# Windowed attention on 64-row matmuls, with exp applied while leaving PSUM and new instruction orders

**Profile.** The page is one execution under the profiler, slowest core; times in us unless marked ns, Lnnn a source line. Parts: engine busy times, 40 slices in busy tenths (PEclk is TensorE's granted clock), DMA queues, the critical chain, the costliest instruction groups (busy, mean ns, idle before and its releaser), DMA issues.

```text
span 460.2 us, 14767 instructions; the slowest of 8 cores (457.9 to 460.2 us)
## 1 busy us (share of the span) xinstructions
PE 429.6 (93%) x5275; PEld 357.2 (78%) x5275; DVE 411.5 (89%) x958; ACT 398.0 (87%) x746; POOL 314.6 (68%) x349
## 2 busy tenths in 40 slices
PE   3687789999999999999999999999999999999984
PEld 1354567878987888888888897888888888888863
DVE  2898899999998999999999999999999999999634
ACT  3764478999989999999999999999999999999961
POOL 2594777976586886497796488778579767665400
PEclk9999799999999999999999999999999999999999
DMA  4704331534331536033338125236306312311300
GB/s 102 253 0 145 82 88 48 138 94 163 64 96 43 137 94 204 26 94 85 103 84 227 36 61 163 61 101 175 82 21 172 86 34 60 95 39 45 95 4 23
DMA packets 22456, 42.84 MB, mean 93 GB/s; under 512 B 4976, under 2 KB 8176, under 8 KB 21744
## 3 DMA queue, kind: packets, MB, share of 16 engines
q1 hardware_dynamic: 22384, 41.90, 33.3%
HBM read 17.65 MB, written 0.26 MB: 39 GB/s over the span
## 4 chain that ended last, share of the span: by engine, by line
PE 78%; ACT 5%; issue 5%; POOL 4%; DVE 4%; DMA 2%; SPq 1%; POOLq 0%; ACTq 0%; DVEq 0%
PE b_sim L573 10%; PE b_pv L626 9%; PE b_proj L642 9%; PE b_proj L602 8%; PE b_c L602 5%; PE b_o L602 4%; PE b_o L589 3%; PE b_o L591 3%; PE b_o L590 3%; PE b_c L666 3%; PE b_o L675 3%; PE b_proj L589 2%; PE b_o L666 2%; PE b_proj L591 2%; PE b_proj L590 2%
## 5 line engine op out<-in xcount | busy, mean ns | idle before, releaser
L902 POOL TENSOR_TENSOR qn<-ropec,ropes 128x512 f32<-128x512 f32 x96 | 122.6, 1285 | 6.5 <-DVE ropes L1090 6.3
L907 POOL TENSOR_TENSOR qn<-qn,rinv 128x512 f32<-128x512 f32 x96 | 98.4, 1044 | 9.0 <-DVE rinv L968 8.8
L1096 DVE TENSOR_REDUCE ss<-sq 128x8 f32<-128x512 f32 x96 | 64.4, 676 | 0.4 <-ACT sq L764 0.2
L926 POOL TENSOR_TENSOR xs_lo<-XS,xs_hi 128x128 fp32r<-128x128 f32 x24 | 11.0, 460 | 64.2 <-ACT xs_hi L759 64.1
L852 POOL TENSOR_TENSOR wqkv_lo<-wqkv,wqkv_hi 128x512 fp32r<-128x512 f32 x36 | 46.5, 1295 | 10.1 <-ACT wqkv_hi L724 10.1
L573 PE MATMUL b_sim<-kpair,qT 128*32 128x128 f32 x1536 | 51.9, 275 | 1.0 <-issue 0.7
L626 PE MATMUL b_pv<-vpair,PT 128*32 128x130 f32 x1536 | 52.5, 276 | 0.2 <-ACT PT L803 0.2
L626 PEld LDWEIGHTS b_pv<-vpair,PT 128*32 128x32 f32 x1536 | 39.5, 108 | 12.2 <-issue 12.0
L642 PE MATMUL b_proj<-OT,wo 128*128 128x128 f32 x384 | 47.1, 276 | 0.1
L573 PEld LDWEIGHTS b_sim<-kpair,qT 128*32 128x32 f32 x1536 | 39.8, 109 | 9.3 <-issue 9.3
L642 PEld LDWEIGHTS b_proj<-OT,wo 128*128 128x128 f32 x384 | 44.8, 192 | 0.7 <-ACT OT L808 0.6
(11 more groups left out here) (182 smaller groups left out, 1223.3 us busy)
## 6 DMA issues: line engine op xcount, KB each, us to landing
vpair<-Vt SPq DMA_DIRECT2D x144, 130.0 KB, 2.5
wqkv<-Wqkv SPq DMA_DIRECT2D x5, 1536.0 KB, 7.5
vpair<-Vt SPq DMA_DIRECT2D x72, 65.0 KB, 2.1
wo<-Wo SPq DMA_DIRECT2D x6, 512.0 KB, 3.8
w<-W SPq DMA_DIRECT2D x6, 341.0 KB, 4.4
wqkv<-Wqkv SPq DMA_DIRECT2D x2, 768.0 KB, 8.2
w<-W SPq DMA_DIRECT2D x6, 192.0 KB, 5.2
Pr<-w_out SPq DMA_DIRECT2D x1, 512.0 KB, 9.9
```

The source lines that it names most:

```text
L902: pool.tensor_tensor(qn[:, c, :], ropec[:, n, :], ropes[:, n, :], ALU.add).then_inc(rope_added.sem, 1)
L907: pool.tensor_tensor(heads8(qn[:, c, :]), heads8(qn[:, c, :]), rinv[:, 8 * c:8 * c + 8].unsqueeze(2).broadcast_to([P, 8, DH]), ALU.mult).t ...
L1096: dve.tensor_reduce(ss[:, 8 * c:8 * c + 8], heads8(sq[:, c % 2, :]), AX.X, ALU.add).then_inc(summed.sem, 1)
```

**Timings so far.**

- median of 3 runs: 462.3 us
- the profiled execution's slowest core, span: 460.2 us
- spans of the 8 cores: 457.9 to 460.2 us
- mean granted TensorE clock, share of full speed: 0.990 to 0.996
- TensorE matmuls busy (PE): 429.6 us, 93% of the span
- TensorE weight loads busy (PEld): 357.2 us, 78%
- VectorE (DVE): 411.5 us, 89%
- ScalarE (ACT): 398.0 us, 87%
- GpSimd (POOL): 314.6 us, 68%
- TensorE's share of the chain that ended last: 78%

**Computes.**

```python
qkv = shift_tokens(x) @ Wqkv                       # 128 -> 3 * 1024
q, k = l2norm(q) * q_scale, l2norm(k) * k_scale    # per head of 64
q = q * cos * scale + rotate_half(q) * sin * scale
k = k * cos / scale + rotate_half(k) * sin / scale
# each window of 32 queries sees its own 32 keys and the 32 before them
sim  = einsum('bhwie,bhwje->bhwij', bq, bk2) * 8.0
attn = softmax(where(mask, -max, sim), -1)
x = einsum('bhwij,bhwje->bhwie', attn, bv2) @ Wo + x
xn = layernorm(shift_tokens(x)) * g + b
a, gate = split(xn @ W1 + b1)
x = (a * gelu(gate)) @ W2 + b2 + x
```

**Modification.** Keys and values of the two heads are no longer padded with zeros. Each head uses its 64 rows of the array: scores go to one of two banks by head of the pair, value products to one of two banks likewise. A key tile is copied by one 128-partition operation. Exp is applied by the operation that moves the transposed scores out of PSUM, in place of an exp before the transpose and a copy after it. `qn`, `Pr`, `PT`, `On`, `xn` and `hm` get a second buffer, `gel` a third slot, the keys one buffer a sequence. The shared banks fall from five to four. The scaling by the inverse deviation moves from VectorE to ScalarE. Row maximum and subtraction, and reciprocal and scaling of the outputs, become separate steps of the tables. The tables are all new: they list steps for a pair of units ("a" and "b"), and the waits are written so that parts of a step may run in any order. The heads are regrouped in `Wo`. The start clears `vwin` and the first 32 key columns alone.

```diff
-        kpair = sb("kpair", [P, PAIRS, 2, WIN + T])
-        vpair = [sb(f"vpair{i}", [P, NW, 2, PAIRS, DH + 1]) for i in range(2)]
+        kT = [sb(f"kT{b}", [P, PAIRS, WIN + T]) for b in range(NB)]
+        vwin = [sb(f"vwin{i}", [P, NW, 2, 4, DH + 1]) for i in range(2)]
...
-                for j in range(4):
-                    for w in range(NW):
-                        m, k0 = 4 * hh + j, (NW * t + w) * WIN
-                        mm = pe.matmul(b_sim[w * WIN:(w + 1) * WIN, j * P:(j + 1) * P], qT[unit % 2][:, m, w * WIN:(w + 1) * WIN],
-                                       kpair[:, m, :, k0:k0 + KEYS], start=False, stop=j == 3 and w == NW - 1, skip_group_check=True)
+                for m in range(PAIRS):
+                    for r in range(2):
+                        rows = slice(r * DH, (r + 1) * DH)
+                        for w in range(NW):
+                            k0 = (NW * t + w) * WIN
+                            mm = pe.matmul(b_sim[r][w * WIN:(w + 1) * WIN, m * KEYS:(m + 1) * KEYS], qT[unit % 2][rows, m, w * WIN:(w + 1) * WIN],
+                                           kT[b][rows, m, k0:k0 + KEYS], start=False, stop=m == PAIRS - 1 and w == NW - 1, skip_group_check=True)
...
-                        mm = pe.matmul(b_pv[:, j // 2, :][w * WIN:(w + 1) * WIN, cols],
-                                       PT[:, hh, j * P + w * WIN:j * P + (w + 1) * WIN],
-                                       vpair[unit % 2][:, w, :, 4 * hh + j, :], start=True, stop=True, skip_group_check=True)
+                            mm = pe.matmul(b_pv[:, r, :][w * WIN:(w + 1) * WIN, i * (DH + 1):(i + 1) * (DH + 1)],
+                                           PT[unit % 2][rows, hh, q0:q0 + WIN], vwin[unit % 2][rows, w, hh, i, :], start=True, stop=True,
+                                           skip_group_check=True)
...
-                    act.activation(dst[0:DH, :, 0, :], src[0:DH], ACT.Copy)
-                    act.activation(dst[DH:P, :, 1, :], src[DH:P], ACT.Copy).then_inc(tr_copied.sem, 1)
+                    dst = kT[b][:, 4 * hh:4 * hh + 4, WIN + t * P:WIN + (t + 1) * P]
+                act.activation(dst, src, ACT.Copy).then_inc(tr_copied.sem, 1)
...
-                need(act, sim_shifted, hh, unit)
-                act.activation(Pr[:, hh, :], Pr[:, hh, :], ACT.Exp, scale=QK_SCALE).then_inc(p_ready.sem, 1)
-
-            def pt_copy(unit, hh):
                 need(act, pt_full, hh, unit)
-                need(act, o_full, hh, unit - 1)
-                act.activation(PT[:, hh, :], bank("pt", hh, unit)[:], ACT.Copy).then_inc(pt_copied.sem, 1)
+                need(act, o_full, hh, unit - 2)
+                act.activation(PT[unit % 2][:, hh, :], bank("pt", hh, unit)[:], ACT.Exp, scale=QK_SCALE).then_inc(p_ready.sem, 1)
...
-                dve.tensor_scalar(lnt[:], bank("mean", 0, unit)[:, 0:P], var_r[:], None, ALU.mult).then_inc(lnt_done.sem, 1)
+                act.activation(lnt[:], bank("mean", 0, unit)[:, 0:P], ACT.Identity, bias=zero[:], scale=var_r[:]).then_inc(lnt_done.sem, 1)
...
-        FILLED = (b_proj[0], b_proj[1], b_o[0], b_o[1], b_c)
+        FILLED = (b_proj[0], b_proj[1], b_o[0], b_o[1])
...
-    words = [(word, FIRST_SLOTS - 1) for word in FIRST[engine].split()]
-    words += [(word, slot) for slot in range(FIRST_SLOTS, UNITS - 1) for word in ORDER[engine].split()]
+    words = [(word, pair) for pair in MIDDLE for word in ORDER[engine].split()]
+    words = [(word, FIRST_PAIR) for word in FIRST[engine].split()] + words
```

More of the change, by code:

```diff
@@ L64 @@
+        proj.3b tr.1a tr.2a pv.1b' w1.2a'""",
     "act": """
[L65 to L71 removed]
@@ L72 @@
-    "pool": """
-        norm.0'''''' norm.2'''''' norm.1'''''' add.3'''''' wl.1'''''' add.0''''' norm.3'''''' add.1''''' wl.2''''''
-        rots.0'''' add.2''''' wl.0''''' xl.0'''' vp.0'''''''""",
+        vc.1a'''' sq.0b'''' dsq.0a''''' sq.1b'''' vc.0b'''' lnt.0a''''' seed.0a'''' trc.3a'''' exp.1b''''' sq.2b''''
+        xn.0a''''' trc.0a'''' sq.3b'''' trc.1a'''' trc.2a'''' seed.1a'''' gelu.2a''''' gelu.0a''''' gelu.1a'''''
+        wh.0a''' wh.2a'''' otc.0b''''' otc.1b''''' wh.0b'''' wh.1b'''' vc.1b'''' wh.1a''' xh.0a''' exp.0a''''
@@ new lines @@
+        sq.1a''' dsq.0b''''' seed.1b'''' sq.0a''' lnt.0b''''' exp.1a'''' sq.2a''' trc.1b'''' trc.0b'''' seed.0b''''
+        xn.0b''''' trc.2b'''' sq.3a''' trc.3b'''' gelu.1b''''' gelu.2b''''' gelu.0b''''' wh.2b'''' otc.0a''''
+        otc.1a'''' vc.0a''' xh.0b''' exp.0b''''""",
+    "dve": """
+        rsq.0b''''' rope.3b''''' rc.1b'''''' rsq.1b''''' on.1b'''''' h.2a'''''' h.0a'''''' rsq.2b''''' h.1a''''''
+        mx.0a''''' sb.0a''''' rsq.3b''''' rsq.4b''''' x2.0a'''''' rsq.5b''''' mx.1a''''' rsq.6b''''' rsq.7b'''''
+        rsq.8b''''' x1.0b'''''' sb.1a''''' rope.1a'''' rc.0a''''' sums.0a'''' on.0a''''' rope.0a'''' sums.1a''''
+        rc.1a''''' rope.2a'''' on.1a''''' rope.3a'''' sums.2a'''' h.1b'''''' h.2b'''''' h.0b'''''' sums.3a''''
+        mx.1b''''' mx.0b''''' rsq.0a'''' x2.0b'''''' sb.0b''''' rsq.1a'''' rsq.2a'''' x1.0a''''' rsq.3a''''
+        rsq.4a'''' rsq.5a'''' rsq.6a'''' rsq.7a'''' rsq.8a'''' sb.1b''''' rope.0b'''' rope.1b'''' rc.0b'''''
+        sums.0b'''' on.0b''''' sums.1b'''' rope.2b'''' sums.2b'''' sums.3b''''""",
@@ new lines @@
+    "pool": """
+        norm.2a' add.0b' add.2b' add.1b' add.3b' wl.2a' rots.0b xl.0a norm.1b' norm.0b' vp.0b'' wl.0b' norm.2b'
+        norm.3b' wl.1a add.1a add.0a wl.1b' wl.0a add.2a wl.2b' add.3a xl.0b norm.3a vp.0a' norm.0a norm.1a""",
+}
+FIRST = {
+    "pe": """
+        proj.1a''' proj.0a''' proj.3a''' v.0a''' proj.2a''' proj.1b''' proj.0b''' v.1a''' v.0b''' proj.3b'''
+        proj.2b''' tr.3a''' tr.0a''' tr.1a''' tr.2a''' v.1b''' qk.0a''' proj.1a'' pt.0a''' proj.0a'' pv.0a'''
+        pt.1a''' proj.2a'' tr.0b''' tr.1b''' pv.1a''' tr.2b''' proj.3a'' tr.3b''' ot.1a''' qk.0b''' ot.0a''' v.1a''
+        v.0a'' wo.0a''' pt.0b''' proj.1b'' proj.0b'' mean.0a''' v.0b'' pv.0b''' tr.3a'' pt.1b''' proj.2b'' ln.0a'''
+        tr.0a'' proj.3b'' tr.1a'' tr.2a'' pv.1b''' w1.2a''' w1.0a''' w1.1a''' qk.0a'' ot.0b''' ot.1b''' v.1b''
+        w2.0a''' wo.0b''' pt.0a'' proj.1a' mean.0b''' proj.0a' pv.0a'' pt.1a'' proj.2a' tr.1b'' tr.0b'' pv.1a''
+        ln.0b''' tr.2b'' proj.3a' tr.3b'' w1.1b''' w1.2b''' w1.0b''' qk.0b'' ot.0a'' ot.1a'' v.0a' w2.0b''' wo.0a''
+        pt.0b'' v.1a' proj.0b' mean.0a'' proj.1b' v.0b' pv.0b'' tr.3a' pt.1b'' proj.2b' ln.0a'' tr.0a' proj.3b'
+        tr.1a' tr.2a' pv.1b'' w1.2a'' w1.0a'' w1.1a'' qk.0a' ot.0b'' ot.1b'' v.1b' w2.0a'' wo.0b'' pt.0a' proj.1a
+        mean.0b'' proj.0a pv.0a' pt.1a' proj.2a tr.1b' tr.0b' pv.1a' ln.0b'' tr.2b' proj.3a tr.3b' w1.1b'' w1.2b''
+        w1.0b'' qk.0b' ot.0a' ot.1a' w2.0b'' v.0a wo.0a' pt.0b' v.1a proj.0b mean.0a' proj.1b v.0b pv.0b' tr.3a
+        pt.1b' proj.2b ln.0a' tr.0a proj.3b tr.1a tr.2a pv.1b' w1.2a'""",
+    "act": """
+        xh.0a''' sq.1a''' sq.0a''' xh.0b''' sq.2a''' vc.0a''' sq.3a'''""",
+    "dve": """
@@ new lines @@
+""",
+    "pool": """
+        xl.0a''' xl.0b''' add.1a''' add.0a''' add.2a''' add.3a''' norm.3a''' norm.0a''' norm.1a''' norm.2a'''
+        add.0b''' add.2b''' add.1b''' xl.0a'' add.3b''' norm.1b''' norm.0b''' norm.2b''' norm.3b''' wl.0a'' add.1a''
+        rots.0b'' add.2a'' wl.1a'' add.0a'' xl.0b'' add.3a'' norm.3a'' vp.0a''' norm.0a'' norm.1a'' norm.2a''
+        add.0b'' add.1b'' add.2b'' add.3b'' wl.2a'' xl.0a' norm.0b'' norm.1b'' vp.0b''' wl.0b'' norm.2b'' norm.3b''
+        add.1a' add.2a' wl.1b'' add.3a' add.0a' wl.2b'' xl.0b' norm.3a' vp.0a'' norm.0a' norm.1a' norm.2a' add.0b'
+        add.2b' add.1b' add.3b' rots.0b xl.0a norm.1b' norm.0b' vp.0b'' norm.2b' norm.3b' wl.1a add.1a add.0a wl.0a
+        add.2a add.3a xl.0b norm.3a vp.0a' norm.0a norm.1a""",
@@ L79 @@
     "pe": """
[L80 to L83, removed]
-    "act": """
[L85 to L94, removed]
@@ new lines @@
+    "pool": """
+        norm.2a'''' add.0b'''' add.2b'''' wl.2a'''' add.3b'''' wl.0b'''' add.1b'''' xl.0a''' norm.0b'''' vp.0b'''''
+        norm.1b'''' norm.3b'''' norm.2b'''' add.1a''' wl.1b'''' wl.2b'''' add.2a''' add.0a''' add.3a''' xl.0b'''
+        vp.0a'''' norm.3a''' norm.0a''' norm.2a''' norm.1a''' add.1b''' add.0b''' add.2b''' norm.2b''' xl.0a''
+        add.3b''' norm.0b''' vp.0b'''' norm.1b''' wl.1a'' norm.3b''' add.0a'' wl.0a'' add.3a'' add.1a'' add.2a''
+        rots.0b'' xl.0b'' norm.0a'' norm.3a'' vp.0a''' norm.1a'' add.0b'' norm.2a'' wl.0b'' wl.2a'' add.1b'' add.2b''
+        norm.0b'' xl.0a' norm.1b'' norm.2b'' vp.0b''' add.3b'' add.0a' norm.3b'' wl.1b'' add.2a' wl.2b'' add.3a'
+        xl.0b' add.1a' norm.3a' vp.0a'' norm.0a' add.0b' norm.2a' norm.1a' add.2b' add.1b' norm.1b' xl.0a norm.2b'
+        norm.0b' vp.0b'' add.3b' norm.3b' add.0a add.1a add.3a add.2a xl.0b norm.0a norm.3a vp.0a' norm.1a norm.2a
+        add.1b add.0b add.2b norm.0b norm.1b norm.2b vp.0b' add.3b norm.3b vp.0a vp.0b""",
@@ L151, in program @@
     steps = []
-    for word, first in words:
```

(123 more changed lines are left out.)

285 lines of the change are left out of this document (186 added, 99 removed), and 8 rows, old and new, of the table BANK.

**Effect.** The kernel now needs 2.6% more time.

The changed kernel takes 475.6 us (median of 4 runs, 472.65 to 483.03), beside 462.6 us of the kernel before: 1.026 times as long, 95% interval 1.020 to 1.032. It is slower, by about 12 us. The run of 483.03 us had one die at a visibly lower clock, so the ratio, its interval and the 12 us are of the other three runs.

A forecast was written before the change was run, and what follows sets the result against it. Three engines were taken to share the limit, TensorE leading by a little, with VectorE setting the pace after the change. Tiles of 15.2 instead of 15.9 us save 15 us over 22 tiles: 462 - 15 = 447 us, 8 in 10 between 430 and 466.

The forecast's parts named there:

- TensorE bounds the kernel before, the others close behind: Between 230 and 350 us: TensorE busy 99.9% at full clock, VectorE and ScalarE 95 to 97% each.
- A halved record costs about 13 ns, 1.0 us a tile saved: Score and value matmuls on TensorE: near 13 ns a record, about 3.3 us a tile instead of 4.3.
- The reason given: TensorE's halved records could need 9 ns each, but issue of twice as many weight loads stops them near 13.
- ScalarE falls by 2 us a tile: ScalarE loses a key copy (0.59 us), merges exp with the copy of P, gains 0.34 us scaling: about 2 us less.
- the 8.2 of the scaling that left it: VectorE was to lose only the 0.34 us scaling, from 15.1 busy us a tile to 14.8.
- VectorE now sets the pace at 97 to 98% busy, so 15.2 us a tile: In each tile, VectorE helped by double buffers becomes the limit: about 15.2 us instead of 15.9.
- Start and end stay: Before and after the 22 tiles: times unchanged, give or take the changed order.
- The strongest other way, a record that can't cost less than 34 ns, 560 us: On TensorE, 3,072 more records add about 100 us; slower by over 0.5% had 0.20 in all.
- The milder form, a floor of 20 ns for 24 us more: TensorE records cost at least near 20 ns: 24 us more, about 485 us; no chance of its own given.
- the 15 that the prediction had: Saving over 22 tiles, each about 15.2 us instead of 15.9: 15 us off 462.

**Why the prediction was wrong.**

The prediction said 447 us, in a range of 430 to 466, and faster by over 0.5% with 0.74; measured were 475.6 us, 1.026 times the time before.

The main cause of the slowdown is TensorE's instruction stream. The change halves the columns of the score and value matmuls but doubles their number, and each float32 matmul is two weight loads and two matmul records. The 256 instructions of a score run are used up in 1.5 us when nothing holds them. A block of 256 that is not there yet comes about 2.5 us after its transfer began, so TensorE stops in the middle of the run: 17.3 us a core in gaps of over 0.4 us, against 0.1 us before. Splitting the old kernel's score and value matmuls in halves, with nothing else changed, took 483.1 us instead of 463.0; part of that is 14.7 us more busy time of the same columns in shorter matmuls, part is gaps. The new kernel with half as many score and value matmuls, each twice as wide, took 440.3 us, though it leaves half of the head pairs out; the columns streamed are the same.

The Trainium skill, "Runtime: NRT & Kernel Launch", section "Instruction fetch mechanics", says that instructions are streamed in 16 KiB blocks of 256 and that crossing a block is mostly hidden. On the block size the trace agrees (67 packets of 16,384 bytes; 24 more of them for 6,148 more instructions). That it is hidden holds for the kernel before (0.9 us of gaps over 8 cores), not for the changed one (138 us).

Step by step:

- **TensorE bounds the kernel before, the others close behind.** Right. The new tables, buffers and 50 us less ScalarE work, with the matmuls put back on 128 rows, took 463.5 us, the old time.
- **A halved record costs about 13 ns, 1.0 us a tile saved.** Right in size: 39.5 us / 3,072 = 12.9 ns for scores, 13.8 ns for products; together 81.8 instead of 104.4 us, 0.94 us a tile. The reason given, that the issue of instructions stops them there, was not tested.
- **ScalarE falls by 2 us a tile.** Right: 398.0 to 348.3 us, 2.1 a tile. VectorE fell by 19.8 us, more than the 8.2 of the scaling that left it. Why its other operations became cheaper stays open; it decides nothing.
- **VectorE now sets the pace at 97 to 98% busy, so 15.2 us a tile.** This is the step that failed. It needs TensorE to run without a break in its 15 us a tile, and it priced the doubled instructions only as a steady rate, not as something to be fetched. Between 170 and 350 us VectorE was busy 91.4% (95.4% before) and TensorE 96.1%, and TensorE stayed the engine that the others wait for. The missing term is +21.1 us of idle TensorE time against the 10.4 us of busy time that the change saved. In the kernel with half as many, twice as wide matmuls VectorE reached 96.6% in that stretch.
- **Start and end stay.** Not quite: the first score matmul began at 58.7 us instead of 56.0, and from the start of the last one to the end it took 25.3 us instead of 20.5. The kernel with the new tables and 128-row matmuls has nearly the same two figures (58.8 and 24.6 us) and still takes the old time, so they don't explain the slowdown.
- **The strongest other way, a record that can't cost less than 34 ns, 560 us.** It did not come: records are as short as expected. The loss came from the number of instructions by another way, and at about an eighth of that size. The milder form, a floor of 20 ns for 24 us more, was summed too high: 6,144 records of 20 ns are 122.9 us, 18.5 more than the 104.4 of before. That its 485 us lies near the measured time is chance.

The clock adds to it. On the slowest core the clock was at 1.2 GHz for 30.7 us (6.8 us on the slowest core before). An estimate from that: 24 us more at half speed is up to 12 us of extra busy time. That goes far to explain why busy time fell by only 10.4 us although scores and products alone fell by 22.6: on the core with 5.3 us at the lower level TensorE was busy 410.3 us, 17.8 less than the same core before. That core took 459.7 us with 12.6 us of gaps.

An estimate for all cores: take from each span its gaps and half of its time at 1.2 GHz. What is left is 440.0 to 444.5 us in the changed kernel and 453.6 to 457.4 before, about 14 us less, near the 15 that the prediction had. So the saving was there, and gaps and lower clock together used it up and cost about 12 us more. How much the gaps cause directly and how much through the clock is not separated by a run, and that gaps bring the lower clock is not shown: the old kernel with halved matmuls had 6.0 to 12.2 us of gaps a core at a clock of 0.984 to 1.000.

The share of each half: with the scores alone back on 128 rows the kernel takes 458.5 us, 1.0% faster than before; with the products alone back it takes 469.8 us. So the score run, 256 instructions without a break, is the more harmful half. Issuing it in quarters between other steps took 495.3 us: the gaps shrank from 17.3 to 2.8 us a core, but VectorE's row maximum then waited 40.4 us for the last quarter between 100 and 400 us, instead of 10.0. Starting the scores earlier in the table, instead of ending them later, was not tried.

**What to carry to other kernels.**

Count TensorE instructions as well as columns: splitting a matmul over row halves saves columns and doubles the instructions, and a long run of short ones must be compared with how fast its instructions arrive (here a block of 256 takes about 2.5 us from the start of its transfer, and no two transfers of a core began less than 3.2 us apart, while the run used a block up in 1.5 us). The mark in a profile is idle time put down to "issue" inside a run of one line, with more packets on the instruction queue. Work taken off engines that are not the limit bought nothing here (463.5 us with 47 us less on ScalarE), and moving part of a run behind other steps can cost more than the gaps that it closes.
